# Moments of both norms in SBUF, one logarithm for the pair, and two products and two GpSimd passes reordered

### What does this kernel compute?

```
Wh  = x @ W                                   # 32 blocks of 64 rows in each batch
e   = leaky(Wh @ a, 0.2)
s   = softmax(adj_diagonal_block * e, axis=-1)
out = s @ Wh
y   = leaky(out @ W1 + b1, 0.01);  y = leaky(y @ W2 + b2, 0.01);  y = y @ W3 + b3
z   = y + out
z   = (z - mean(z)) / sqrt(var(z) + 1e-5) * ln_g + ln_b      # first norm
res = x + z
res = (res - mean(res)) / sqrt(var(res) + 1e-5)              # second norm
```

### What does the change do?

- The moments of both norms go into one SBUF tensor `[128, 2, 4, 2]` (norm, tile, mean and variance), double buffered. The squares accumulate straight into it, and so do the aggregates of the second norm.
- VectorE's copy of the first variance and its addition of epsilon to the second are gone, with their semaphores.
- One logarithm with epsilon as its bias takes both variances of the pair, where there were two.
- VectorE's first Newton instruction stands behind the first `e_sums` and the reciprocal, and the second Newton instruction behind the second `e_sums`.
- GpSimd makes the output of group `n - 4` between the scores and the shift of group `n + 3`, instead of ahead of both.
- TensorE's bias product of a group (ones times the bias rows, which opens the group's accumulation in PSUM) is issued one turn earlier, between the attention products and the y2 products.

```diff
-        var1 = [sb(f"var1_{i}", [P, TG]) for i in range(2)]
-        var2 = [sb(f"var2_{i}", [P, TG]) for i in range(2)]
+        moments = [sb(f"moments{i}", [P, 2, TG, 2]) for i in range(2)]
...
-        stat = lambda g, j: stat_ps[g % 2].rearrange("p (k s j) -> p k s j", k=2, j=2)[:, :, :, j]
+        stat = lambda g, j: moments[g % 2][:, :, :, j]
...
             for n in range(1, LAST):
+                scores(n + 3)
                 normalised(n - 4)
-                scores(n + 3)
                 shifted_scores(n + 3)
...
-            def first_variance(g):
-                if real(g):
-                    wait(dve, var1_made, g)
-                    V.tensor_copy(stat(g, 1)[:, 0, :], var1[g % 2][:, :]).then_inc(var1_copied, 1)
-
-            def second_variance(g):
-                if real(g):
-                    wait(dve, mv_made, g, 2)
-                    V.tensor_scalar(var2[g % 2][:, :], stat(g + 1, 1)[:, 1, :], EPS, None,
-                                    op0=ALU.add).then_inc(var2_made, 1)
...
-                    wait(dve, var1_copied, min(g, GROUPS - 1))
+                    wait(dve, var1_made, min(g, GROUPS - 1))
...
-                        last = V.bn_aggr(stat_ps[(g + 1) % 2][:, 2 * (TG + s):2 * (TG + s) + 2], stats[g % 2][:, s, :])
+                        last = V.bn_aggr(moments[(g + 1) % 2][:, 1, s, :], stats[g % 2][:, s, :])
...
             for n in range(1, LAST):
-                first_variance(n - 1)
-                second_variance(n - 2)
                 maxima(n + 3)
                 exp_sums(n + 2)
-                newton_1(n - 1)
                 e_sums(n + 4, 0)
                 inverses(n + 2)
+                newton_1(n - 1)
+                e_sums(n + 4, 1)
                 newton_2(n - 1)
-                e_sums(n + 4, 1)
                 e_sums(n + 4, 2)
...
-                    wait(act, var1_copied, g - 2)
+                    wait(act, half_made, g - 2)
                     for s in range(TG):
                         last = S.activation(sq_junk[:, s, :], z_ps[g % 3][:, s, :], ACT.Square, scale=F ** -0.5,
-                                            accum_out=var1[g % 2][:, s:s + 1])
+                                            accum_out=moments[g % 2][:, 0, s, 1:2])
...
-            def first_log(g):
-                if real(g):
-                    wait(act, var1_made, g)
-                    S.activation(lnv[g % 2][:, 0, :], var1[g % 2][:, :], ACT.Ln, bias=eps[:, 0:1]).then_inc(ln1_made, 1)
-
-            def second_log(g):
-                if real(g):
-                    wait(act, var2_made, g)
-                    S.activation(lnv[(g + 1) % 2][:, 1, :], var2[g % 2][:, :], ACT.Ln).then_inc(ln2_made, 1)
+            def logs(g):
+                if real(g) or real(g - 1):
+                    k = slice(0 if real(g) else 1, 2 if real(g - 1) else 1)
+                    wait(act, var1_made, min(g, GROUPS - 1))
+                    wait(act, mv_made, g - 1, 2)
+                    S.activation(lnv[g % 2][:, k, :], stat(g, 1)[:, k, :], ACT.Ln, bias=eps[:, 0:1]).then_inc(ln_made, 1)
...
-            def z_of_sx(g):
+            def bias_3(g):
                 if real(g):
                     wait(pe, r_made, g - 3, 2)
                     T.matmul(z_ps[g % 3][:, :, :], ones[:, :], each_tile(b3_rows), start=True, stop=False)
+
+            def z_of_sx(g):
+                if real(g):
                     for s in range(TG):
                         T.matmul(z_ps[g % 3][:, s, :], sx[g % 2][:, s * P:(s + 1) * P], Wc[:, :], start=False, stop=False)
...
                 attend(n + 1)
+                bias_3(n + 1)
                 z_of_y2(n)
```

More of the change, by code:

```diff
@@ L105, in program @@
         small = lambda at, n: [own_ps[:, at + n * i:at + n * (i + 1)] for i in range(2)]
-        stat_ps = small(144, 4 * TG)
         half_ps = small(176, 2 * TG)
@@ L129, in program @@
         l2_done, y2_made, z_done = sem("l2_done"), sem("y2_made"), sem("z_done")
-        var1_made, var1_copied, ln1_made = sem("var1_made"), sem("var1_copied"), sem("ln1_made")
-        var2_made, ln2_made = sem("var2_made"), sem("ln2_made")
+        var1_made, ln_made = sem("var1_made"), sem("ln_made")
         y0_made, half_made, corr_made, rstd_made = sem("y0_made"), sem("half_made"), sem("corr_made"), sem("rstd_made")
@@ L539, in root @@
                     k = slice(0 if real(g) else 1, 2 if real(g - 1) else 1)
-                    wait(act, ln1_made, min(g, GROUPS - 1))
-                    wait(act, ln2_made, g - 1)
+                    wait(act, ln_made, g)
                     wait(act, rstd_made, g - 2)
@@ L579, in _ @@
                 prob_copy(n + 1)
-                first_log(n - 1)
-                second_log(n - 2)
+                logs(n - 1)
                 root(n - 1)
@@ L652, in _ @@
             pe.wait_ge(b3_made, 3)
+            bias_3(0)
             z_of_sx(0)
@@ L655, in _ @@
             attend(1)
+            bias_3(1)
             pe.wait_ge(W3c_made, 1)
```

### What did one profiled run look like?

The page is one execution under the profiler, slowest core; times in us unless marked ns, Lnnn a source line. Parts: engine busy times, 40 slices in busy tenths (PEclk is TensorE's granted clock), DMA queues, the critical chain, the costliest instruction groups (busy, mean ns, idle before and its releaser), DMA issues. The chain is left out here.

```text
span 188.4 us, 4529 instructions
## 1 busy us (share of the span) xinstructions
PE 168.9 (90%) x1009; PEld 127.0 (67%) x1009; DVE 163.2 (87%) x1007; ACT 161.4 (86%) x619; POOL 139.7 (74%) x236
## 2 busy tenths in 40 slices
PE   2859899999999999999999999999999999999400
PEld 1345677778777777777877777877777777777200
DVE  1485479999999999999999999999999999877780
ACT  2355799999999999999999999999999999988621
POOL 4233566688888888888988888888888888984633
PEclk9978999999999999999999999999999999999955
DMA  4889996778777657667665666676735111131113
GB/s 109 217 199 213 207 221 174 187 221 217 210 214 196 193 158 208 188 165 192 169 171 168 189 189 186 197 195 186 207 117 167 56 56 36 37 100 61 56 56 111
DMA packets 70075, 30.12 MB, mean 160 GB/s; under 512 B 20000, under 2 KB 70048, under 8 KB 70048
## 3 DMA queue, kind: packets, MB, share of 16 engines
q1 hardware_dynamic: 68480, 29.31, 59.3%
q10 hardware_dynamic: 1568, 0.53, 1.2%
HBM read 21.43 MB, written 8.39 MB: 158 GB/s over the span
## 5 line engine op out<-in xcount | busy, mean ns | idle before, releaser
L243 POOL TENSOR_SCALAR o<-r,rstd,nmr 128x128 f32<-128x128 f32 x96 | 41.9, 452 | 7.8 <-DVE nmr L353 7.7
L614 PEld LDWEIGHTS sx_ps<-pT,x 128*128 128x128 f32 x256 | 34.2, 195 | 15.9 <-issue 15.8
L235 POOL TENSOR_TENSOR u<-x,b_bc 128x512 f32<-128x512 f32 x32 | 40.8, 1276 | 0.0
L229 POOL TENSOR_TENSOR score<-score,smax 128x256 f32<-128x256 f32 x32 | 19.6, 612 | 25.8 <-DVE smax L298 25.8
L639 PE MATMUL z_ps<-W3c,y 128*128 128x128 f32 x256 | 37.0, 288 | 1.7 <-ACT y L515 1.7
L361 DVE SCALAR_TENSOR_TENSOR z_ps<-z_ps,rstd,g_bc 128x128 f32<-128x128 f32 x128 | 36.2, 351 | 0.2
L523 ACT ACTIVATE sq_junk<-z_ps 128x128 f32<-128x128 f32 x128 | 33.6, 276 | 1.9 <-PE z_ps L639 1.6
L614 PE MATMUL sx_ps<-pT,x 128*128 128x128 f32 x256 | 34.7, 280 | 0.5 <-ACT pT L496 0.5
L639 PEld LDWEIGHTS z_ps<-W3c,y 128*128 128x128 f32 x256 | 31.0, 191 | 6.1 <-ACT y L515 1.8
L633 PEld LDWEIGHTS z_ps<-Wc,sx 128*128 128x128 f32 x256 | 33.6, 192 | 1.5 <-issue 0.3
L289 DVE CUSTOM_DVE_ANT_0 e_junk<-xe,own_ps 128x128 f32<-128x128 f32 x128 | 32.9, 280 | 1.1 <-DMA xe<-in_x 1.1
(11 more groups left out here) (65 smaller groups left out, 238.7 us busy)
## 6 DMA issues: line engine op xcount, KB each, us to landing
x<-in_x SPq DMA_DIRECT2D x32, 256.0 KB, 3.2
out<-o SPq DMA_DIRECT2D x32, 256.0 KB, 3.2
xe<-in_x SPq DMA_DIRECT2D x63, 128.0 KB, 3.4
adj<-in_adj SPq DMA_DIRECT2D x64, 64.0 KB, 2.9
W_sb<-in_L_gnn_W ACTq DMA_DIRECT2D x3, 64.0 KB, 3.2
xe<-in_x ACTq DMA_DIRECT2D x1, 128.0 KB, 3.0
W_sb<-in_L_gnn_W SPq DMA_DIRECT2D x1, 64.0 KB, 1.9
b_bc<-in_L_gnn_b ACTq DMA_DIRECT2D x1, 64.0 KB, 4.2
```

Source lines behind the costliest of these rows:

```text
L235: pool.tensor_tensor(u[g % 4][:, :, :], xt[g % RING][:, :, :], each_tile(b_bc), ALU.add).then_inc(u_made, 1)
L243: last = pool.tensor_scalar(o[g % RING][:, s, :], r[g % RING][:, s, :], rstd[(g + 1) % RING][:, 1, s:s + 1], nmr[g % RING][:, s:s + 1], op ...
L614: last = T.matmul(sx_ps[:, s * P:(s + 1) * P], xt[g % RING][:, s, :], pT[g % 2][:, s, :, :].rearrange("p t i -> p (t i)"), start=True, sto ...
```

### What were the times without the change?

| what | value |
|---|---|
| time, median of 3 runs (lowest to highest) | 190.91 us (190.34 to 191.31) |
| profiled execution: time, span | 190.18 us, 188.4 us |
| busy over the span: TensorE, VectorE, ScalarE, GpSimd | 168.9, 163.2, 161.4, 139.7 us |
| attention products (L614) start in two turns that follow each other | 99.84 and 104.87 us |
| y2 products (L639) start, y2 (L515) runs | 100.82 us; 100.08 us for 0.69 us |
| first layer (L621) starts, turn of the probabilities (L604) starts | 101.82 us; 102.68 us |
| second layer (L626) starts | 104.00 us |
| GpSimd, score minus maximum (L229), idle before it | 0.73 us in that turn |
| PE busy in slices of 4.7 us, in tenths | 2859899999999999999999999999999999999400 |

### What was expected?

ScalarE was taken as the limit: 29 turns gaining 0.09 to 0.15 us give 2.6 to 4.4 us, the drain perhaps 0.3. So 191 less 3.1 makes about 187.8 us, between 185.0 and 190.4.

### Did it help?

The edit hardly moved the run time (+0.45%).

The changed kernel takes 191.25 us, the one before 190.51 us, medians of 18 runs each. The ratio is 1.0045, with a 95% interval of 1.003 to 1.006: slightly slower, where 187.8 us had been forecast. The profiled execution took 191.25 us; its span is 189.4 us, 1.0 us longer than before.

The account below looks back on a forecast made before the run.

Parts of the forecast that it names:

- ScalarE is the limit: ScalarE's path from logarithm to y2 sets the steady turn; one logarithm less gains 0.09 us, up to 0.15.
- The bias product goes into TensorE's wait: Moved before the y2 products, it costs about 0.1 us and saves 0.21; second layer issued up to 0.2 us earlier.
- VectorE only loses two instructions and a wait: In each turn VectorE loses two instructions (104.05 to 104.25) and a wait for the root of about 0.1 us.
- GpSimd has slack: GpSimd has time to spare in the steady turn, so its new order changes nothing on ScalarE's path.
- The drain gives 0.3 us: The closing chain through copy, logarithm, root and Newton gets perhaps 0.3 us shorter.
- The sum: Over the whole kernel, 191 less 3.1 makes about 187.8 us.
- The way to the other side: Small SBUF accesses or later Newton delay scaled z; bias product stops TensorE 0.1 us a turn: 193.5 us; slower 0.07.

### Why was the prediction wrong?

**The main cause.** The prediction had 187.8 us, and 191.25 us was measured. The change moved the variances that VectorE's first Newton instruction reads from PSUM to SBUF, where its other input already was. Started while GpSimd's u = x + b pass runs, that instruction stood still until the pass ended: nine times in the steady part 1.09 to 1.25 us instead of 0.17 us. With one small copy added that gives it its variances from PSUM again, and nothing else changed, the kernel took 187.64 us (ratio to before 0.9866), 3.6 us less than the 191.25 us of the change. With the new orders alone, variances in PSUM, the Newton instruction started 0.09 us behind the pass's start as well and took 0.17 us each time. The copy's own timing has a part in it, as it also delays the pass. With the copy made but the variances read from SBUF, the kernel took 189.64 us (ratio 0.9955), so about half of the gain over the change is timing and half the operand. In one quick execution of that kernel, of 188.9 us, the timing alone kept the steady part free (27 turns in 133.47 us, against 136.74 us in the change); the holds left were 0.66 us at the start and 1.21 us in the drain.

**ScalarE is the limit, and one logarithm less gives 0.09 us a turn.** The size came out right once the holds were gone: the turn fell from 5.02 to 4.93 us. But it took two parts of the change together. With the moments and the one logarithm alone the turn was 4.98 us, since y2 then came 0.12 us behind the root, 1.06 us after TensorE's second layer had started.

**The bias product goes into TensorE's wait, saves 0.1 us of its time and lets the second layer start up to 0.2 us earlier.** The direction was right and the size was too large. Put back where it was, in the kernel free of holds, it cost 0.05 us a turn (189.13 us against 187.64 us). With two logarithms still in place the three new orders together gave 190.53 us against 190.68 us, which is nothing.

**VectorE only loses two instructions and a wait.** This is the step that failed: it left out that an instruction which stays could become longer. The instructions did go, 64 of them, but VectorE's busy time rose from 163.2 to 166.7 us. The prediction counted instructions and durations, and took the Newton instruction to keep its 0.17 us with another operand's place. In the kernel before, that instruction read one 128x8 input from PSUM and one from SBUF; the change made them two from SBUF. What it brought was 0.9 to 1.1 us of standing still in one turn of three, about 3.4 us over 27 turns. In the steady part of the kernel before, every VectorE instruction with two tensor inputs reads one of them from PSUM, so its trace does not show that case, and the prediction didn't ask why a 4-column variance had been carried into PSUM by an instruction of its own.

**GpSimd has slack, so its order changes nothing on the path.** Wrong together with the step above. Its slack was real (0.73 us of idle time in a turn), but GpSimd's order, VectorE's order and ScalarE's path together set when the x + b pass starts against the Newton instruction. Before, the pass started 0.20 us behind it (100.29 against 100.09 us); with the moments and the one logarithm alone still 0.02 us behind; with the new orders alone 0.09 us ahead of it. So neither part alone was held in the steady turns, the first because the Newton instruction won the race, the second because it had an input in PSUM. Together they were held one turn in three.

**Why the loss is as small as 0.45%.** The nine holds add some 0.95 us each to VectorE, about 8.5 us, but the 27 turns between the first and the 28th took 136.74 us against 133.34 us in the kernel with the copy, 3.4 us more. A held turn takes 5.54 us, 0.61 us over the 4.93 us of a free one, and the turn after it only 4.70 us, 0.23 us under. That is 0.38 us lost for each hold, and 3.4 us for nine. The rest of each hold must have gone into time that VectorE had to spare, which was not measured by itself. The 3.4 us eats the 2.3 us that the kernel with the copy gains over the one before (135.62 less 133.34), and leaves 1.1 us of loss.

**The drain gives 0.3 us.** What follows the 28th turn gave about 0.2 us, although the product of mean and root was held for 1.17 us there; in the kernel with the copy it gave 0.6 us (27.44 us against 28.07).

**The sum.** 191 less 3.1 is 187.9 us, where 187.8 was written; nothing hangs on it.

**The way to the other side.** The prediction's rival was that small accesses in SBUF, or the later Newton instruction, delay the scaled z, so that the bias product stops TensorE for 0.1 us a turn: 193.5 us. Two things were right in it, the place and that the scaled z is late (107.60 us in a held turn, 1.79 us after the Newton instruction began, against 0.85 us in the turn before). The mechanism, a VectorE instruction that stands still behind GpSimd, was not seen. The measured loss of 0.45% falls just within the half per cent that had been given 0.13; a gain had been given 0.80. That it is so small is no merit of the prediction: a gain of 2.3 us and a loss of 3.4 us that it did not foresee nearly cancel.

### What carries over to other kernels?

Before a small operand is moved from PSUM to SBUF, list for each VectorE instruction that reads it where its other input lies, and look in the trace at what GpSimd runs at that moment; a copy into PSUM that looks wasteful may be what keeps the instruction free (here 0.17 us a turn of copying, and 3.6 us less in all). In the changed trace, compare busy time with instruction counts (fewer instructions and more busy time is the sign of a hold) and read minimum, median and maximum of a line, as a mean of 535 ns hid 0.17 and 1.1 us. Parts of a change can each be harmless and harmful together when they move two instructions past each other, so time them apart and together.

### What did the runs show of the hardware?

- The hold isn't always over when the GpSimd instruction that ran at its start ends. With the x + b pass in four pieces of 0.46 us, nine holds ended 0.03 us behind the piece that ran (the Newton instruction took 0.31 to 0.49 us), and three ended only when four pieces and the next pass were done (2.18 to 2.31 us). In the changed kernel that next pass follows as closely, and all nine long holds ended with the x + b pass. The page "SBUF — State Buffer" of the Trainium skill, section "Summary: rules for kernel authors", has it that the second one is blocked until the first finishes; in those three turns the measurement is longer than that, and it decides. What chooses between the two lengths was not found.
- Which memory the operand lies in decides, at the same timing. With about 0.16 us of GpSimd's score pass (a tensor_tensor of 0.61 us) left, the first Newton instruction took 0.15 to 0.16 us with one input in PSUM and 0.19 to 0.20 us, to 0.03 us behind the pass's end, with both in SBUF. So that pass holds it as well as x + b does.
- Not every GpSimd instruction that reads SBUF held a VectorE instruction with two SBUF inputs. In the changed kernel the product of mean and root (two SBUF inputs) took 0.12 us under the output's tensor_scalar passes. The timeline of one such place:

```profile
159.36 1.36 POOL L241 TENSOR_SCALAR o<-r,rstd,nmr 128x128 f32<-128x128 f32 x3
160.34 0.12 DVE L340 SCALAR_TENSOR_TENSOR nmr<-moments,rstd 128x4 f32<-128x4 f32 x1
```

  Its median over the kernel is 126 ns; the one that met the x + b pass, at 164.80 us, took 1.17 us. In eight of the nine places where it ran wholly within one output pass of 128x128, it took 0.12 to 0.13 us and that pass is recorded with 0.49 to 0.50 us where its others have 0.44 to 0.46: there GpSimd seems to have been the one that gave way. GpSimd's spans are rough, and one other under the output passes took 0.34 us, so whether this is a difference between the two kinds of pass or of timing within them stays open.
